# Keys placed by DMA, rotary embedding on GpSimd, and a written-out order, in a fused attention and gated-linear kernel

### What is the reference?

```python
xn = layernorm(x)                                  # (1, 1024, 512)
q = rope((xn @ Wq) by 32 heads of 16);  k = rope((xn @ Wk) by 8 heads of 16);  v = (xn @ Wv) by 8 heads
s = softmax(causal(q @ k.T / 4)) @ v               # four query heads share one key head
s = s @ Wo
# ffn: weight is quantised by groups of 128 inputs
scale = max(mean(abs(g)), 1e-8)                    # per row and group
w_q = where(g/scale > 0.5, 1, where(g/scale < -0.5, -1, 0)) * scale
out = x + s * silu(xn @ w_q.T)
```

### What was edited?

The planner is replaced by literal strings, one letter per step and engine, and a string of PSUM units; the steps within a kind keep their sequence. The keys are transposed once per tile, split into `k_high` and `k_low`, stored to memory, and loaded six times per half into `kst`; its rows of ones come by DMA as well. The projection weights come in four chunks per matrix, each with its own semaphore, and the projection steps alternate between the query columns and the key/value columns of a chunk. The sign instructions work on 512 columns at a time, and GpSimd multiplies the scale in. The rotary embedding moves from VectorE (three products) and GpSimd (the sum) to GpSimd alone, from a copy `rope_a` that ScalarE makes of the projection.

```diff
-ORDERS, HOMES, PLANNED = plan()
+ORDER = {"PE": "xpppppppxpppppxppxpppxppqpppxpxpxpqpppkppp...",
+    "POOL": "rrqqrrqrrqrrssskkkskkkkkkkkksskkkkkskkkkkskkkkkkkkskkksaakkksakkkkskkkskkakkkskkskkkkkkskkkkkakkkaaa",
+    "SP": "fffflklllsslssllsklslwxxxssllsslxslloososllxsssoxxxoooo", ...}
+ORDERS, HOMES = in_order()
...
+            def k_load(i):
+                sp.wait_ge(k_low_done, SPAN * (i + 1))
+                for part, tile in enumerate((k_high, k_low)):
+                    sp.dma_start(k_home[i, part], tile[:, :].bitcast(F32)).then_inc(k_stored, 16)
+                sp.wait_ge(k_stored, 32 * (i + 1))
+                for r in range(2):
+                    for slot, part in enumerate((0, 0, 1)):
+                        to = kst[r * ROW + slot * HD:r * ROW + (slot + 1) * HD, :, i * W:(i + 1) * W].bitcast(F32)
+                        sp.dma_start(to, k_home[i, part].rearrange("(g d) t -> d g t", d=HD)).then_inc(k_in[i], 16)
...
             def rope_sum(t):
-                pool.wait_ge(rope_done, t + 1)
+                pool.wait_ge(qk_copied, t + 1)
...
-                pool.tensor_tensor(roped[:, t % 2, :], rope_a[:, :], rope_b[:, :], ALU.add).then_inc(roped_done, 1)
+                pool.tensor_tensor(turned[:, :, 0:HALF], qk[:, :, HALF:HD], over_heads(sin_sb, 0, HALF), ALU.mult).then_inc(rope_done, 1)
+                pool.tensor_tensor(turned[:, :, HALF:HD], qk[:, :, 0:HALF], over_heads(sin_sb, HALF, HD),
+                                   ALU.mult).then_inc(rope_done, 1)
+                pool.tensor_tensor(a, qk, over_heads(cos_sb, 0, HD), ALU.mult).then_inc(rope_done, 1)
+                pool.wait_ge(rope_done, 3 * (t + 1))
+                pool.tensor_tensor(roped[:, t % 2, :], roped[:, t % 2, :], rope_b[:, :], ALU.add).then_inc(roped_done, 1)
 
             def quantise(c):
-                pool.tensor_tensor(w_lin[:, c, :], w_pos, w_neg, ALU.subtract).then_inc(quant_done, 1)
+                pool.tensor_tensor(w_pos[:, c, :], w_pos[:, c, :], w_neg[:, c, :], ALU.subtract).then_inc(sign_done, 1)
+                pool.wait_ge(sign_done, c + 1)
+                pool.tensor_tensor(by_block(w_lin, c), by_block(w_pos, c), over_blocks(q_scale, c), ALU.mult).then_inc(quant_done, 1)
...
             def v_out(t):
-                act.wait_ge(rope_done, t + 1)
+                act.wait_ge(qkv_done, t + 1)
...
+                wait(act, roped_done, t)
+                act.activation(rope_a[:, :], banks_flat[:, b * W:b * W + QK], ACT.Copy).then_inc(qk_copied, 1)
...
-            def k_split(t):
...
             def k_out(t):
-                act.activation(kst[:, :, t * P:(t + 1) * P], by_chunk(src), ACT.Copy).then_inc(k_placed, 1)
+                act.activation(k_high[:, t % SPAN * P:(t % SPAN + 1) * P], bank[:, MISC_BANK, 0:P],
+                               ACT.Copy).then_inc(k_high_done, 1)
...
-            def signs(c, i):
+            def signs(c):
+                dve.tensor_tensor(by_block(w_pos, c), by_block(w_lin, c), over_blocks(q_above, c), ALU.is_gt)
+                dve.tensor_tensor(by_block(w_neg, c), by_block(w_lin, c), over_blocks(q_below, c),
+                                  ALU.is_lt).then_inc(signs_done, 1)
-            def rotate(t):
...
             def k_rest(t):
+                dve.tensor_tensor(k_low[:, tile], bank[:, MISC_BANK, 0:P], k_high[:, tile],
+                                  ALU.subtract).then_inc(k_low_done, 1)
...
             def project(t, i):
-                    pe.wait_ge(wqkv_in, 48)
+                c, b = i // 2, unit_banks("project", t, 0)
+                if t == 0 and i % 2 == 0:
+                    pe.wait_ge(wqkv_in[c], 48)
...
             def k_turn(t):
-                for g in range(NG):
-                    at = unit_banks("k_turn", t) * W + g * P
-                    both = k_parts[:, g, :, :].rearrange("p r n -> p (r n)")
-                    last = pe.matmul(banks_flat[:, at:at + P], both, ident_r[:, :], start=True, stop=True)
+                pe.transpose(bank[:, MISC_BANK, 0:P], roped[:, t % 2, D:QK], ident[:, :]).then_inc(k_turned, 1)
 
             def score_for_max(n, s, p, h):
-                pe.wait_ge(k_placed, SPAN * (h + 1))
+                pe.wait_ge(k_in[h], 96)
```

More of the change, by code:

```diff
@@ L100, in blocks_needed @@
     return max(need) + 1
[L107 to L218, removed]
-    add("SP", "w_fetch", (), 0.5, [("PE", "project", NT - 1, 2 * DC - 1)])
-    for k, (t, lo, hi) in enumerate(PARTS):
-        if k < SPAN:
-            add("SP", "x_again", (t,), 0.5, [("ACT", "normalise", NT - 1)])
-        elif k < TAIL:
-            add("SP", "x_again", (t,), 0.5, [("SP", "write", FULL_TILES[t % SPAN])])
-        if k < SPAN or k >= TAIL:
-            add("SP", "write", (t,), 0.5, [("POOL" if k < TAIL else "DVE", "add", k)])
-        misc = "misc" if k < TAIL else None
-        copied = [("ACT", "merge", k - 2)] if k >= TAIL + 2 else []
-        add("PE", "merge", (k,), 0.107 * (hi - lo), [("DVE", "back", blocks_needed(k) - 1)] + copied, misc, [("ACT", "merge", k)])
-        used = [("PE", "out", k - 2, PARTS[k - 2][2] - 1)] if k >= 2 else []
-        add("ACT", "merge", (k,), 0.6, [("PE", "merge", k)] + used)
-        for c in range(lo, hi):
-            add("PE", "out", (k, c), 0.854, [("ACT", "merge", k), ("SP", "w_fetch")], misc if c == lo else None, [("DVE", "finish", k)])
-        adder = "POOL" if k < TAIL else "DVE"
-        old = [("POOL" if k - 2 < TAIL else "DVE", "add", k - 2)] if k >= 2 else []
-        add("DVE", "finish", (k,), 0.7, [("PE", "out", k, hi - 1)] + old)
-        again = [("SP", "x_again", t)] + [("POOL", "add", TAIL - 1)] * (k >= TAIL)
-        add(adder, "add", (k,), 1.3 if k < TAIL else 0.7, [("DVE", "finish", k)] + again)
-    return steps
@@ L242, in plan @@
-def plan():
-    steps = all_steps()
-    ahead = {e: {kind: list(reversed(x)) for kind, x in kinds.items()} for e, kinds in steps.items()}
-    reading = {kind: {x[0]: x[1] for x in steps[e][kind]} for kind, e in FED.items()}
-    orders = {e: [] for e in steps}
-    until = {e: 0.0 for e in steps}
-    known, homes, held = dict(ARRIVALS), {}, []
-    free = {"unit": list(range(UNITS)), "misc": [0]}
-    fed = {kind: [] for kind in FED}
-    tiles, last, now, times = "full", None, 0.0, set(ARRIVALS.values())
-    def come(facts):
-        return all(known.get(f, 1e9) <= now for f in facts)
-    def turn(kind, args, takes):
-        key = TURNS_FOR["PE"][kind] + CHANGE * (TILES.get(kind, "full") != tiles)
-        if kind in FED:
-            fed[kind] = [x for x in fed[kind] if x[1] not in known]
-            left = max(0.0, until[FED[kind]] - now) + sum(x[0] for x in fed[kind])
-            key += SLOPE[kind] * left - HURRY[kind] * (left < SHORT[kind])
-        elif kind in ("linear", "out", "project") and not takes:
-            key -= GO_ON
-        elif kind == "value":
-            more = ahead["PE"]["value"][-2:-1]
-            key -= AFTER_ROUND * (last == "value") + MORE_ROUNDS * any(come(x[2]) for x in more)
-        if kind in FIRST and args[0] < SPAN:
-            key += AT_FIRST + FIRST.index(kind)
-        return key
-    while any(x for kinds in ahead.values() for x in kinds.values()):
-        for h in [h for h in held if come(h[2])]:
-            free[h[0]].append(h[1])
-            held.remove(h)
-        started = False
-        for e in steps:
-            if until[e] > now + 1e-9:
-                continue
-            best = None
-            for kind, rank in TURNS_FOR[e].items():
-                if not ahead[e][kind]:
-                    continue
-                args, cost, needs, takes, frees = ahead[e][kind][-1]
-                if (takes and not free[takes]) or not come(needs):
-                    continue
-                key = turn(kind, args, takes) if e == "PE" else rank
-                if best is None or key < best[0]:
-                    best = (key, kind)
-            if best is None:
-                continue
-            kind = best[1]
-            args, cost, needs, takes, frees = ahead[e][kind].pop()
-            step, begin, hop = (kind, *args), now, HOP + LANDING.get(kind, 0.0) * (e == "SP")
-            if takes:
-                homes[step] = free[takes].pop(0)
-                held.append((takes, homes[step], frees))
-            if e == "PE":
-                ready, split, hop = max([known[f] for f in needs], default=0.0), TILES.get(kind, "full"), PE_HOP
-                if split != tiles:
-                    begin = max(until[e] + DRAIN, now) + LEAD[split]
-                else:
-                    begin = max(until[e], ready + LEAD[split], now + LEAD[split] * (now - until[e] > 1e-6))
-                tiles, last = split, kind
-                if kind in FED:
-                    fed[kind].append((reading[kind][args], (FED[kind], *step)))
-            orders[e].append(step)
-            until[e] = begin + cost
-            known[(e, *step)] = begin + cost + hop
-            times |= {until[e], known[(e, *step)]}
```

(169 more changed lines are left out.)

87 lines of the change are left out of this document (36 added, 51 removed).

### What does the profiler show before the change?

One profiled execution on the slowest core, in us unless ns is written; L12 is line 12 of the kernel. 1 busy time (PEld: TensorE's weight loads), 2 busy tenths in 40 slices (PEclk: granted clock), 3 DMA queues, 4 the chain that ended last, 5 costly groups with the idle time before them and its releaser, 6 DMA issues.

```text
span 361.0 us, 6441 instructions
## 1 busy us (share of the span) xinstructions
PE 336.4 (93%) x2048; PEld 153.7 (43%) x2048; DVE 265.1 (73%) x756; ACT 202.2 (56%) x282; POOL 77.6 (21%) x127
## 2 busy tenths in 40 slices
PE   1999998996999999999999999999999999999973
PEld 0555756553344453444434343333334333434331
DVE  1799989788447988989897998888988968310016
ACT  3563524028456566356466475666657577989710
POOL 3014432022223123212202002203030040321411
PEclk9999996996589999999999999999999999999998
DMA  7703055002203222202200200402104010000003
GB/s 258 251 29 116 3 92 83 6 12 110 45 2 56 44 50 47 49 2 47 45 1 5 44 5 0 87 22 65 42 31 77 2 62 2 5 1 2 0 2 116
DMA packets 11919, 17.32 MB, mean 48 GB/s; under 512 B 2352, under 2 KB 4144, under 8 KB 11888
## 3 DMA queue, kind: packets, MB, share of 16 engines
q1 hardware_dynamic: 10544, 16.26, 19.1%
q10 hardware_dynamic: 1344, 0.66, 0.6%
HBM read 8.26 MB, written 2.36 MB: 29 GB/s over the span
## 4 chain that ended last, share of the span: by engine, by line
PE 79%; DVE 8%; issue 5%; DMA 3%; ACT 2%; SPq 1%; POOL 1%; POOLq 0%; DVEq 0%; ACTq 0%
PE bank L951 19%; PE bank L935 16%; PE bank L916 12%; PE bank L968 9%; PE bank L884 9%; PE bank L995 6%; DMA w_qkv<-L_attn_Wv 2%; PE bank L959 2%; DVE bank L784 2%; PE bank L905 2%; DVE m_neg L779 1%; PE bank L983 1%; DVE shift L718 1%; DMA qst<-q_high 1%; SPq L532 1%
## 5 line engine op out<-in xcount | busy, mean ns | idle before, releaser
L678 ACT ACTIVATE probs<-bank 128x1024 f32<-128x1024 f32 (+2 forms) x160 | 147.1, 940 | 78.9 <-PE bank L935 78.5
L784 DVE CUSTOM_DVE_ANT_0 bank<-bank,causal 128x128 f32<-128x128 f32 (+3 forms) x256 | 118.5, 521 | 31.2 <-PE bank L916 30.7
L779 DVE TENSOR_REDUCE m_neg<-bank 128x2 f32<-128x1024 f32 x64 | 77.2, 1222 | 10.7 <-PE bank L916 10.3
L951 PE MATMUL bank<-probs,v_all 128*32 128x512 f32 (+3 forms) x768 | 81.5, 509 | 0.1
L935 PE MATMUL bank<-qst,kst 50*128 50x512 f32 (+3 forms) x384 | 73.5, 420 | 2.9 <-DVE m_neg L779 1.4
L607 POOL TENSOR_SCALAR_AFFINE_SELECT probs<-probs 128x512 f32<-128x512 f32 x64 | 40.6, 637 | 134.1 <-ACT probs L678 133.7
L935 PEld LDWEIGHTS bank<-qst,kst 50*128 50x128 f32 x384 | 34.4, 190 | 80.5 <-issue 79.7
L916 PE MATMUL bank<-kst,qst 48*128 48x512 f32 (+3 forms) x384 | 65.3, 385 | 2.9 <-ACT kst L669 1.2
L884 PE MATMUL bank<-w_qkv,xnT 128*128 128x256 f32 (+1 forms) x128 | 49.1, 518 | 1.8 <-DMA w_qkv<-L_attn_Wv 1.8
L916 PEld LDWEIGHTS bank<-kst,qst 48*128 48x128 f32 x384 | 35.7, 192 | 29.4 <-issue 25.9
L968 PE MATMUL bank<-w_linT,xnT 128*128 128x512 f32 x64 | 36.5, 661 | 0.0
(11 more groups left out here) (63 smaller groups left out, 217.4 us busy)
## 6 DMA issues: line engine op xcount, KB each, us to landing
x_ring<-L_attn_x SPq DMA_DIRECT2D x16, 256.0 KB, 3.1
qst<-q_high SPq DMA_DIRECT2D x64, 64.0 KB, 2.3
qst<-q_low SPq DMA_DIRECT2D x32, 64.0 KB, 2.3
out<-x_ring SPq DMA_DIRECT2D x8, 256.0 KB, 2.1
w_qkv<-L_attn_Wq SPq DMA_DIRECT2D x1, 1024.0 KB, 7.2
probs<-L_ffn_weight SPq DMA_DIRECT2D x1, 1024.0 KB, 10.5
w_qkv<-L_attn_Wo SPq DMA_DIRECT2D x1, 1024.0 KB, 5.1
qst<-m_home SPq DMA_DIRECT2D x32, 8.0 KB
```

Source lines behind the costliest of these rows:

```text
L678: act.activation(to, pair_view(b, p, w), ACT.Exp, scale=SM_SCALE).then_inc(exp_done, 1)
L779: dve.tensor_reduce(to, pair_view(b, p, w), AX.X, ALU.max, negate=True).then_inc(max_taken, 1)
L784: last = dve.tensor_tensor_reduce(scores, scores, causal[:, W - w:W], -1.0, -LOWEST, ALU.add, ALU.min, accum_out=to[:, i, r:r + 1])
L951: last = pe.matmul(bank[j * 2 * HD:(j + 1) * 2 * HD, ACC_BANK, W - w:W], v_all[:, g, kt, :], probs[:, r % PROBS, j, W - w:W], start=(kt == ...
```

### What were the times without the change?

| what | before |
|---|---|
| time, median of 3 | 364.98 us (363.89 to 365.09) |
| profiled execution, its time and its span | 363.1 us, span 361.0 us |
| busy PE / DVE / ACT / POOL | 336.4 / 265.1 / 202.2 / 77.6 us |
| mean granted TensorE clock | 0.962 |
| chain that ended last, by engine | PE 79%, DVE 8%, issue 5%, DMA 3% |
| maxima on DVE (L784, L779): busy | 122.8 us and 77.2 us |
| first and last start of L784 | 51.1 us and 308.8 us |

### What was predicted before the run?

TensorE, busy 93% of the span, was taken as the bound. 365 - 8.7 (key turning) - 1.5 (weight chunks) - 3 (clock) + 3 (collisions) = about 355; small waits may give 2 more: 353 us, between 342 and 364.

### What happened to the run time?

Change in run time: +8.3%.

The changed kernel takes 394.14 us (median of 4, 392.52 to 397.2) where the kernel before takes 364.44 us in the same runs: a ratio of 1.0826, 95% interval 1.0751 to 1.0902. It is 29.7 us slower. The profiled execution took 392.52 us with a span of 390.4 us. An execution that took over 1.5% longer than the fastest of its kernel counts as slow and is left out, so three of the times further down are medians of three executions and not of four.

The account below looks back on a forecast made before the run.

Parts of the forecast that it names:

- the keys' way through memory: Key store and six loads per half: estimated at ten to fifteen microseconds, hidden, moving the first maximum from 51 to about 65 us.
- a gain of 3 us: Stretches at lowered granted clock, about 9 us of full-speed work: a new order may avoid part, counted as 3 us.
- The saving on TensorE: Eight key-turning products per token tile, 10.1 us in all, give way to one transpose per tile, about 1.4 us: saves 8.7 us.
- The chunked weights: Before the first projection: weights in chunks take away most of a 1.8 us wait, credited with 1.5 us.
- The rotation on GpSimd: Four GpSimd passes a tile, about 4.7 us, against some 8 us of TensorE projections a tile, so GpSimd keeps up.
- The first maximum: Start of VectorE's running maxima of the scores: moves from 51 to about 65 us because keys go through memory.
- 3 us for collisions: Score maxima: VectorE allows the last no earlier than 293 us, TensorE about 300 us; this tightness is charged 3 us.
- VectorE as the limit: After 65 us VectorE stays only 88% busy, last maximum at 324 us, time about 378 us; chance of slower 0.15.

### Why was the prediction wrong?

The kernel was forecast at 353 us, in a range of 342 to 364; it took 394.1 us. The main cause of the loss is the transfer of the keys: 1.5 MB a half go back into the key rows, and TensorE stood still behind both transfers. With an eighth of that data moved and all else left as it was, the kernel took 373.4 us, which is 20.7 of the 29.7 us. With only the second half's loads cut it took 385.1 us, so 9.0 us belong to the second half's loads and the other 11.7 us to the first half's.

The step that failed is this one: the keys' way through memory was estimated at ten to fifteen microseconds and called "hidden behind the remaining projections". No row stood behind the estimate, and in the sum the step stands at nothing. Both halves of that sentence were wrong. From the issue of the store to the first maximum it took 18.8 us (59.8 to 78.6 us), of which 15.5 us went to the six loads: they filled the DMA engines (share 1.06 to 1.09) at 116 to 120 GB/s, and at 118 GB/s their 1.5 MB (six times 256 KB) last 13.3 us. And it was not hidden: the loads were issued at 63.1 us, the projections that the order puts ahead of the first maximum were over at 64.9 us, and the written order does not let TensorE pass over a step that isn't ready. It had projection steps of the last tiles left, but they stood behind that maximum and ran from 79.5 us on.

The second half's loads did not appear in the sum at all. The keys of the second half are needed late, so their own delay costs nothing; what costs is that the small loads of the blocks at work were issued behind them, on the same queue and into full DMA engines. TensorE waited 9.7 us for those, and with the second half's loads cut to an eighth no such wait was over 2.2 us. Whether a later place in the order or another queue would have avoided it was not run.

The clock was taken as a gain of 3 us, though the forecast said that a new order could also make new idle time. It went that way. While TensorE had no product to run in the first hole, the granted clock fell from 1.00 to 0.50, which is the 1.2 GHz level, and it did so again behind the second, from 160 to 170 us. The mean was 0.930 where it had been 0.962. With an eighth of the key data it was 0.967 (0.950 to 0.959 in the executions without a trace), and the same products took 326.3 us, not 330.4. Not every fall comes with a hole: the page of the changed kernel has a granted clock of 0.7 in its thirtieth and thirty-first slices, where TensorE is 90% busy or more. So the runs price the waits and the clock behind them together, and not the clock by itself.

The saving on TensorE was about right: 8.7 us forecast for turning the keys once per tile, 7.3 us measured (10.1 to 2.8 us). The chunked weights were credited with 1.5 us and cost about as much at the start: the 1.8 us wait before the first projection is gone, but the wait for the first normalised tile is now 9.5 us, not 6.8, and the first projection starts at 11.2 us, not 9.7. The trace shows why: ScalarE now issues ten DMAs, eight of them for the chunks, until 6.6 us, and starts its first activation at 7.9 us, although the variance that it reads was ready at 4.8 us. In the kernel before it issued four until 3.1 us and started at 5.2 us.

The rotation on GpSimd was sized rightly (4.7 us a tile forecast, 0.90 + 0.91 + 1.54 + 1.54 = 4.9 us measured), and it is not the cause: put back on VectorE it left the time at 396.3 us with the loads whole, and at 374.9 us where an eighth of the key data was moved, each within 2.2 us of the same kernel with the rotation on GpSimd.

The first maximum was forecast at 65 us and the last at about 300 us, with 3 us for collisions between a late start and a busy VectorE. VectorE started the first at 79.4 us and was done with the last at 344.6 us. Even with an eighth of the key data they came at 68.2 and 321.8 us. The stretch between them, first in the kernel before and then in that run (length; busy us of PE, PEld, DVE, ACT and POOL; granted clock, DMA share, GB/s):

```profile
51.10:309.50 258.40, 250.59 (x1589) 109.48 (x1589) 216.53 (x638) 147.32 (x192) 50.15 (x91) 0.95 0.19 38
68.20:321.80 253.60, 236.79 (x1567) 105.08 (x1565) 213.19 (x628) 146.72 (x191) 56.93 (x100) 0.96 0.20 41
```

The maxima start 17 us later, but the stretch is only 4.8 us shorter. TensorE has 13.8 us less to do in it and stands idle for 16.8 us, where it had been 7.8 us. So the charge of 3 us was too small: 9.0 us of idle time were added. The rival that was named, VectorE as the limit (88% busy, 378 us), is not shown to be the reason: VectorE was busy 84% of the stretch in both kernels, and in the changed kernel it was idle for 50.7 us ahead of the maxima with the causal mask, nearly all of it waiting for TensorE.

The last 9.4 us (373.4 against 364.1 us) are not settled. In the run with an eighth of the key data TensorE is idle for 41.3 us, where it had been 24.6; of the 16.7 us more, 9.0 lie in the stretch of the maxima and 7.7 ahead of it, and no single wait behind the one at the start is over 2.4 us. Moving the store of the rows of ones, which also come by DMA, behind the loads of the token tiles took 4.0 us off the changed kernel; whether it does so with the small loads wasn't run. How much the order by itself costs was not run either: with the keys placed by TensorE again and all else left, the kernel took 382.8 us, but TensorE then stood 9.1 us at steps for which that order had left no room.

### What carries over to other kernels?

A round trip through memory that takes work off the busiest engine is priced by the bytes that come back and the rate that a transfer of that shape reaches, not by its latency, and then it is laid against the steps that the order really puts in that gap. A bulk transfer that nobody needs yet still costs when a small urgent one is queued behind it: look at what is issued next on the same queue. An order written for one set of steps need not fit another: check it again when a step changes.
